# Row of maxima through a block transpose and four copies, with the maxima's scores issued ahead of the scores

### Which function is being tuned?

```python
dots = jnp.einsum('bhid,bhjd->bhij', q, k) * SCALE      # 1024 x 1024 for each head
attn = jax.nn.softmax(dots, axis=-1)                    # subtracts the row's maximum
attn = jnp.einsum('bhij,hg->bgij', attn, mix)
out  = jnp.einsum('bhij,bhjd->bhid', attn, v)
```

### What does the change do?

The column of maxima is kept in 32 x 32 blocks: `mcol` has 32 columns for each half, of which only the first is written. After the second half's reduction VectorE transposes the blocks into `mturn`, and ScalarE copies the row out of it in four pieces of 64 elements, negated by the copy's scale. The two matmuls of `max_row` and the negated identity go. `max_scores` waits for the reduction that read MX before it instead of the row copy, and it is issued ahead of `scores`, except in the second half where other work uses MX.

```diff
-        mcol = a_sb("mcol", [P, 2, 2], f32r)
-        negid = a_sb("negid", [P, P], f32r)
+        mcol = a_sb("mcol", [P, 2, 2 * DH], f32)
+        mturn = a_sb("mturn", [P, 2, 2 * DH], f32)
...
             def max_scores(n, k, p, head=None):
                 st, q, _ = par_of(k)
-                if p == 0:
-                    wait(pe, s_mrow, n)
-                    if q == 0:
-                        wait(pe, s_stk[st], head)
-                else:
-                    wait(pe, s_red, 2 * n + 1)
+                wait(pe, s_red, 2 * n + p)
+                if p == 0 and q == 0:
+                    wait(pe, s_stk[st], head)
...
-            def max_row(n, k):
-                wait(pe, s_red, 2 * n + 2)
-                for p in range(2):
-                    last = mm(MX[0:1, p * P:(p + 1) * P], mcol[:, k % 2, p:p + 1], negid[:, :], True, True)
-                last.then_inc(s_mt, 1)
...
                         values(n, k, p, range(0, 2), split if k == 0 and p == 0 else None)
-                        if p == 0 and not (last and k == 7):
-                            max_row(n + 1, k + 1)
...
                         values(n, k, p, range(2, 4))
+                        early = p == 0 or not (more or (k == 1 and (through is not None or route is not None)))
+                        if early and not (last and k >= 6):
+                            max_scores(n + 2, k + 2, p, head)
                         if not (last and k == 7):
                             scores(n + 1, k + 1, p)
-                        if not (last and k >= 6):
+                        if not early and not (last and k >= 6):
...
             def row_copy(n, k):
                 st, q, _ = par_of(k)
                 wait(act, s_mt, n + 1)
-                copy(qst[st][MROW:MROW + 1, q * QT:(q + 1) * QT], MX[0:1, 0:QT]).then_inc(s_mrow, 1)
+                row = qst[st][MROW:MROW + 1, q * QT:(q + 1) * QT].rearrange("o (p b t) -> o b p t", p=2, t=DH)
+                for b in range(P // DH):
+                    last = copy(row[:, b, :, :], mturn[b * DH:b * DH + 1, k % 2, :].rearrange("o (p t) -> o p t", p=2),
+                                scale=-1.0)
+                last.then_inc(s_mrow, 1)
...
             def take_max(n, k, p):
                 wait(dve, s_mx, 2 * n + p + 1)
-                nc.vector.tensor_reduce(mcol[:, k % 2, p:p + 1], MX[:, :], AX, ALU.max).then_inc(s_red, 1)
+                nc.vector.tensor_reduce(mcol[:, k % 2, p * DH:p * DH + 1], MX[:, :], AX, ALU.max).then_inc(s_red, 1)
+                if p == 1:
+                    wait(dve, s_mrow, n - 1)
+                    wait(dve, s_red, 2 * n + 2)
+                    nc.vector.transpose(mturn[:, k % 2, :], mcol[:, k % 2, :]).then_inc(s_mt, 1)
```

More of the change, by code:

```diff
@@ L259, in build @@
         s_ones = sem("s_ones")
-        s_negid = sem("s_negid")
         s_wload = sem("s_wload")
@@ L1011, in x_transpose @@
                 if j == 0:
-                    wait(pe, s_mrow, B * UNITS)
+                    wait(pe, s_red, 2 * B * UNITS)
                 wait(pe, t_xnl, j)
@@ L1085, in batch @@
                 conv(b, 3, 1)
-                max_row(n, 0)
                 conv(b, 3, 2)
@@ L1107, in _ @@
             pe.wait_ge(s_ones, 2)
-            pe.wait_ge(s_negid, 1)
             prepare(0, 2)
@@ L1224, in _ @@
             act.wait_ge(s_const, 7)
-            copy(negid[:, :], ident[:, :], scale=-1.0).then_inc(s_negid, 1)
             act.wait_ge(s_tri, 1)
@@ L1482, in _ @@
                 nc.vector.memset(f(kst[i][MROW:MROW + 1, :]), 1.0).then_inc(s_ones, 1)
+            nc.vector.memset(mcol[:, :, :], 0.0).then_inc(s_ones, 1)
+            dve.wait_ge(s_ones, 3)
             def weights(gs):
```

### What does the profiler show before the change?

One profiled execution on the slowest core, in us unless ns is written; L12 is line 12 of the kernel. 1 busy time (PEld: TensorE's weight loads), 2 busy tenths in 40 slices (PEclk: granted clock), 3 DMA queues, 4 the chain that ended last, 5 costly groups with the idle time before them and its releaser, 6 DMA issues.

```text
span 2856.5 us, 50685 instructions
## 1 busy us (share of the span) xinstructions
PE 2757.4 (97%) x20202; PEld 2593.5 (91%) x20202; DVE 2249.8 (79%) x3463; ACT 1464.8 (51%) x1883; POOL 1285.9 (45%) x985
## 2 busy tenths in 40 slices
PE   6999999999999999999999999999999999999995
PEld 5899989998999999998999899989999899988785
DVE  6777788778878888878877887888877888868563
ACT  3455445553555355544555355544555355568670
POOL 4144523544245514652355524651464325547883
PEclk9999999999999999999999999999999999999997
DMA  2556030102102121203111210202110211147775
GB/s 108 210 185 225 16 106 23 32 26 97 38 26 72 45 64 45 69 11 103 42 31 56 90 45 25 73 30 79 23 46 11 96 33 31 58 126 241 246 254 195
DMA packets 96336, 238.02 MB, mean 83 GB/s; under 512 B 19704, under 2 KB 24386, under 8 KB 96102
## 3 DMA queue, kind: packets, MB, share of 16 engines
q1 hardware_dynamic: 87014, 217.84, 23.2%
q0 software_dynamic: 9088, 16.94, 1.7%
HBM read 131.23 MB, written 105.30 MB: 83 GB/s over the span
## 4 chain that ended last, share of the span: by engine, by line
PE 74%; DVE 8%; POOL 7%; issue 6%; ACT 3%; DMA 1%; POOLq 0%; SPq 0%; DVEq 0%; ACTq 0%
PE PV L755 48%; PE MX L755 13%; PE ST L755 12%; POOL yrows L713 3%; POOL acc L641 1%; DVE E L1571 1%; ACT xr L1222 1%; DVE E L1572 1%; DVE rt L1576 1%; POOL idx L706 1%; DVE mcol L1606 1%; POOL rows L666 1%; DVE vt L1554 1%; POOL rt L634 1%; DVE ul L1530 1%
## 5 line engine op out<-in xcount | busy, mean ns | idle before, releaser
L641 POOL TENSOR_TENSOR acc<-acc,tmp 128x256 f32<-128x256 f32 x448 | 707.3, 1579 | 1298.0 <-DVE tmp L1625 1296.0
L1222 ACT ACTIVATE Eh<-ST 128x1024 fp32r<-128x1024 f32 x512 | 525.1, 1026 | 736.4 <-PE ST L755 736.4
L1606 DVE TENSOR_REDUCE mcol<-MX 128x1 fp32r<-128x1024 f32 x512 | 626.1, 1223 | 252.6 <-PE MX L755 252.3
L755 PE MATMUL PV<-vh,Eh 128*128 128x258 f32 x4096 | 767.3, 289 | 0.0
L755 PE MATMUL PV<-vh,El 128*128 128x258 f32 x4096 | 747.0, 284 | 0.0
L755 PE MATMUL PV<-vl,Eh 128*128 128x256 f32 x4096 | 737.1, 282 | 4.4 <-DVE vl L1601 4.4
L755 PEld LDWEIGHTS PV<-vh,Eh 128*128 128x128 f32 x4096 | 632.4, 190 | 50.4 <-issue 6.7
L1611 DVE TENSOR_TENSOR El<-E,Eh 128x1024 fp32r<-128x1024 f32 x512 | 637.8, 1246 | 0.4
L755 PEld LDWEIGHTS PV<-vl,Eh 128*128 128x128 f32 x4096 | 598.4, 190 | 6.1 <-DVE vl L1601 6.1
L755 PEld LDWEIGHTS PV<-vh,El 128*128 128x128 f32 x4096 | 597.5, 190 | 0.0
L1222 ACT ACTIVATE E<-ST 128x1024 f32<-128x1024 f32 x512 | 522.4, 1020 | 0.0
(11 more groups left out here) (269 smaller groups left out, 3340.2 us busy)
## 6 DMA issues: line engine op xcount, KB each, us to landing
rows<-xr SPq DMA_DIRECT2D x68, 520.0 KB, 6.4
stk<-rt SPq DMA_DIRECT2D x64, 512.0 KB, 2.8
kst<-stk SPq DMA_DIRECT2D x192, 128.0 KB, 2.6
qst<-stk SPq DMA_DIRECT2D x192, 128.0 KB, 3.0
wt<-wall SPq DMA_DIRECT2D x39, 514.0 KB, 4.0
wt<-wall SPq DMA_DIRECT2D x39, 512.5 KB, 4.8
xrow<-rows SPq DMA_DIRECT2D x39, 260.0 KB, 3.5
xr<-in_x_dram SPq DMA_DIRECT2D x8, 512.0 KB, 3.3
```

Of the source, the lines that this page charges most:

```text
L641: nc.gpsimd.tensor_tensor(acc[:, ic, :], acc[:, ic, :], tmp[:, p, :], ALU.add).then_inc(s_acc, 1)
L755: return nc.tensor.matmul(o, w, m, start=start, stop=stop)
L1222: return nc.scalar.activation(o, i, func, **kw)
L1606: nc.vector.tensor_reduce(mcol[:, k % 2, p:p + 1], MX[:, :], AX, ALU.max).then_inc(s_red, 1)
```

### How fast was the old version?

| what | value |
| --- | --- |
| time, median of 3 runs | 2855.39 us (2848.82 to 2857.03) |
| the profiled execution's own time, its span | 2858.23 us, 2856.5 us |
| TensorE (PE) busy | 2757.4 us, 97% |
| VectorE (DVE) busy | 2249.8 us, 79% |
| ScalarE (ACT) busy | 1464.8 us, 51% |
| granted TensorE clock, mean | 0.989 |
| granted TensorE clock, 720 to 1000 us and 1020 to 1290 us | 1.00 |
| row copies (ACT qst<-MX) | 256, 372 ns each |
| TensorE's waits for qst (row) | 6.1 us in all, 14 times |

### What was expected?

TensorE, busy for 97% of the span, was taken to bound the kernel. From 2855 us, 44 us of row matmuls go and about 10 us of waits come back: 2821 us, between 2808 and 2850 us.

### What happened to the run time?

Run time stayed within half a per cent, down by 0.41%.

The changed kernel took 2842.29 us (median of 5 runs, 2838.88 to 2846.88) against 2855.39 us before. The ratio is 0.9959 with a 95% interval of 0.9942 to 0.9977: 0.4% faster, about 13 us, and a little over a third of the 34 us that were forecast.

A forecast was written before the change was run, and what follows sets the result against it.

The forecast's parts named there:

- The matmuls that go: TensorE, every unit: the row's matmuls cost 0.17 us a unit, so 256 units without them give 44 us.
- The transpose is ready while ScalarE still takes exponentials: VectorE, busy 79%: the added short transpose has its result ready before ScalarE finishes its exponentials.
- the order does not change the distance between scores: Second half's scores to next unit's: one half, 3.83 us without the row's matmuls; maxima's scores precede both, so distance stays.
- ScalarE has about 1.3 us for the four copies and needs 0.9 us: ScalarE before the next unit's scores: about 1.3 us left, four copies estimated at 0.9 us; ordinary units don't wait.
- About 10 us back in all: 16 weight-splitting units wait some 0.3 us, 14 row-normalising units 0.3 us beyond their present 0.4 us: about 10 us lost.
- The way to a slower kernel: ScalarE's four copies cost 1.64 us, every unit waits 0.35 us for its row: about 2911 us; chance of slower 0.10.

### Why was the prediction wrong?

The main cause: the four copies leave ScalarE only about 0.1 us of slack between the second half's exponentials and the next unit's scores, so the weight splits and row normalisations that stand there, hidden or half hidden before, are paid by TensorE in full. Of some 39 us that TensorE won, about 28 us were given back, 21 us of them in the units with this work and 7 us at the start of each image, where the copies come behind the transpose. With nothing but this work moved to a place where ScalarE is idle, the kernel took 2817.5 us (2815.0 to 2819.4) in place of 2842.3 us, 3.5 us below the forecast 2821 us.

Two places on which the steps below rest. In the kernel before, the exponential ahead of a weight split that starts at 1156.41:

```profile
1155.51 1.02 ACT L1222 ACTIVATE E<-ST 128x1024 f32<-128x1024 f32 x1
```

In the changed kernel, VectorE, ScalarE and TensorE in the first unit of the fourth image:

```profile
1013.46 0.24 DVE L1604 STREAM_TRANSPOSE mturn<-mcol 128x64 f32<-128x64 f32 x1
1013.74 1.05 ACT L1211 ACTIVATE qst<-mturn 1x64 fp32r<-1x64 f32 x4 [0.36 <-DVE mturn L1604]
1014.84 0.73 PE L754 MATMUL ST<-qst,kst 97*128 97x256 f32 x4 [0.61 <-ACT qst L1211]
```

- **The matmuls that go** were forecast at 0.17 us a unit, 44 us. A plain pair of 8 units went from 62.61 to 61.40 us, so a unit won 0.15 us, and 256 units win 39 us. This step held within 5 us.
- **The transpose is ready while ScalarE still takes exponentials**: in ordinary units this held, at 1.89 us after the second half's scores against 2.64 us for the start of ScalarE's copies. It held because of the new order: with scores ahead of the maxima's scores again, it is ready 2.73 us after them, and the kernel took 2886.6 us. The forecast had said that the order does not change the distance between scores, which is true (3.86 against 3.85 us from a second half's scores to the next unit's), and had not seen that the transpose needs it.
- **ScalarE has about 1.3 us for the four copies and needs 0.9 us**: this is the step that failed. The four copies took 1.05 us. ScalarE took them up 2.64 us after the scores' start, and not 2.50 us, for they begin only 0.03 us behind the end of the exponential, while the weight split of the kernel before, from whose start at 1156.41 the 2.50 us was read, began 0.12 us ahead of the end of its exponential (1155.51 + 1.02). The last copy ends 2.64 + 1.05 = 3.69 us after the scores' start, a waiting matmul starts 0.05 us behind it, and the distance between two scores is 3.85 us: 0.1 us of room, in place of the 0.4 us (1.3 less 0.9) that the waits were reckoned with. And a group of scores that had to wait takes 0.1 us more than one that flows (0.73 against 0.64 us). So a fifth copy of 0.25 us ahead of the four lengthened every ordinary unit by 0.25 to 0.28 us and the kernel to 2902.9 us.
- **About 10 us back in all**: 16 units that split weights were to wait 0.3 us each, and 14 that normalise rows 0.3 us more than before. The first follows from the 0.4 us of room; the second does not follow from the forecast's own figures: 1.64 us of normalising and 0.9 us of copies against 1.3 us leave a wait of 1.2 us, 0.8 us more than the 0.4 us before, and 14 times that is 11 us. So this term was too small by its own sum, whatever the room.
- **What was given back**, read from the lengths of pairs: a plain pair's saving of 1.21 us leaves what the others gave back. Where rows are normalised, a pair of 8 units gave back 65.49 - (65.03 - 1.21) = 1.67 us, 7 times, 11.7 us; that is 0.83 us for each of its two units, near the 0.8 us of the forecast's own figures, but in part by luck: the room was 0.1 us and not 0.4, and such a unit had lost not 0.4 but 0.7 us before (8.53 against 7.83 us). Where weights are split, it gave back 65.49 - (64.40 - 1.21) = 2.30 us, 4 times, 9.2 us; three of the four units with a split went from 7.82 to between 8.30 and 8.41 us, 0.62 to 0.73 us over the 7.68 us of their neighbours, which is the split's own length (0.63 to 0.73 us), where 0.3 us were forecast. The fourth, in which TensorE has other matmuls too, went from 9.62 to 9.64 us. And each image's first pair, which the forecast put at nothing, gave back 61.76 - (62.11 - 1.21) = 0.86 us, 8 times, 6.9 us. There the copies wait for the transpose (they start at 1013.74), and TensorE stands 0.61 us until they are done. With one copy of 0.415 us in place of four, which leaves out three of the four blocks' maxima, the first unit of this image took 7.30 us instead of 7.93 us; before the change it took 7.32 us.
- **The sum**: together 28 us in place of 10: 39 - 28 = 11 us, beside the 13 us measured. These are sums from one image each; over all images the pairs of the profiled execution became 12.4 us shorter. Some 3 us of that go with the clock: in the kernel before, the first pairs of the last two images took 63.6 us instead of 62.1 us, at a granted clock of 0.97 where the changed kernel had 1.00. Whether the change has a part in that is not shown. At the same mean granted clock of 0.992 an execution of the kernel before took 2848.2 us and one of the changed kernel 2842.3 us.
- **The way to a slower kernel**, four copies as long as four normalising activations (1.64 us), did not come about: they took 1.05 us. But it was near: a fifth copy, 1.3 us in all, turned the gain into a loss of 1.6%.

A sentence of the Trainium skill bears on the failed step: "ScalarE: Activation LUTs", section "What ACT_TABLE_LOAD costs", has 186 ns plus 0.833 ns an element for an activation with immediate scale and bias, measured on tiles of 128 partitions, and says that activations back to back overlap by some 93 ns. Estimates from these figures are 239 ns for a copy of 64 elements and about 0.68 us for four. The trace comes near the first (253 ns measured) and does not agree with the second: these copies did not overlap, and four took 1.05 us.

### What carries over to other kernels?

When work leaves the bounding engine for one that is half idle, reckon the new work against the distance between two uses on the critical engine, from the end of what stands ahead of it in its own queue, with the last load of the consumer counted in; a busy share of 51% did not show it here. If the slack comes out within a few tenths of a microsecond, look at what else stands in the same place in some of the rounds, because there the whole of it can be paid, and move that to where the engine waits anyway. Four small copies cost four fixed parts: one copy of 256 elements took 0.415 us and four of 64 took 1.05 us.

### What did the hardware show that was not expected?

- Row copies never overlapped the activation ahead of them. In an ordinary unit a second exponential begins 0.11 us before the first has ended (1034.78 + 1.03 against 1035.70), but the copies began 0.01 us or more behind the end of what stood ahead of them, and four of 253 ns, back to back, took 1.05 us.
- In the kernel before, weight splits and row normalisations behind an exponential began 0.11 to 0.12 us before its end; in the changed kernel the same instructions began 0.02 to 0.03 us after it. With one copy in place of four the overlap was there again (1150.40 against 1149.50 + 1.02 us). What it hangs on was not tried and stays open; it is worth 0.14 us of the stretch.
- A 128x64 transpose in 32 x 32 blocks took 245 ns on VectorE, and started 0.11 us behind the end of the reduction that it waits for (1034.42 + 1.22 to 1035.75).
